# Rotary turn of q and k kept in PSUM, items worked in pairs, and the row normalisation moved to ScalarE

**Profile.** How to read it: one execution, slowest core, us unless ns; L and a number is a source line. 1 busy time by engine, 2 the same in 40 slices (tenths; PEclk the granted TensorE clock), 3 DMA queues, 4 the chain that set the end, 5 groups by cost and what they waited for, 6 DMA issues and landing times. The chain is left out here.

```text
span 4257.6 us, 76504 instructions
## 1 busy us (share of the span) xinstructions
PE 3917.1 (92%) x25948; PEld 1544.1 (36%) x25948; DVE 3355.8 (79%) x5748; ACT 2494.4 (59%) x4666; POOL 349.6 (8%) x401
## 2 busy tenths in 40 slices
PE   8985798878869999999999999999999999998878
PEld 5643465546412222222222222222222222224546
DVE  3248553327989999999999999999999999973416
ACT  1243112202315888888888888888888888885202
POOL 0013310000550000000000000000000000000001
PEclk9997899878958999999999999999999999999879
DMA  3000003350321101101001011011011011002271
GB/s 95 0 0 0 0 0 118 149 208 22 118 52 23 28 9 27 25 11 27 19 17 27 10 26 27 5 31 27 5 30 28 5 27 31 5 9 85 112 282 40
DMA packets 85534, 187.62 MB, mean 44 GB/s; under 512 B 20472, under 2 KB 45592, under 8 KB 82248
## 3 DMA queue, kind: packets, MB, share of 16 engines
q1 hardware_dynamic: 85320, 184.35, 14.3%
HBM read 162.39 MB, written 17.04 MB: 42 GB/s over the span
## 5 line engine op out<-in xcount | busy, mean ns | idle before, releaser
L1733 DVE TENSOR_REDUCE mp<-ps 128x1 f32<-128x512 f32 x4096 | 2539.8, 683 | 48.6 <-PE ps L1619 31.9
L1538 ACT ACTIVATE pb<-ps 128x512 f32<-128x512 f32 x4096 | 2113.1, 604 | 547.8 <-PE ps L1684 547.6
L1619 PE MATMUL ps<-k_high,q_high 64*128 64x512 bf16 x4096 | 1438.3, 388 | 46.1 <-DMA k_high<-qk_parts 35.0
L1684 PE MATMUL ps<-q_high,k_high 64*128 64x512 bf16 x4096 | 1312.5, 379 | 0.0
L1679 PE MATMUL ps<-q_rest,k_rest 35*128 35x512 bf16 x4096 | 1225.4, 380 | 0.0
L1639 PE MATMUL ps<-pb,vst 128*32 128x512 f32 x8200 | 1092.4, 605 | 0.7 <-ACT pb L1538 0.7
L1679 PEld LDWEIGHTS ps<-q_rest,k_rest 35*128 35x128 bf16 x4096 | 305.2, 93 | 990.2 <-ACT pb L1538 839.0
L1619 PEld LDWEIGHTS ps<-k_high,q_high 64*128 64x128 bf16 x4096 | 383.6, 94 | 647.8 <-DVE mp L1733 494.6
L1684 PEld LDWEIGHTS ps<-q_high,k_high 64*128 64x128 bf16 x4096 | 383.1, 95 | 100.0 <-issue 0.3
L243 ACT ACTIVATE hT<-ps,b 128x512 f32<-128x512 f32 x128 | 87.9, 687 | 312.0 <-PE ps L267 312.0
L1639 PEld LDWEIGHTS ps<-pb,vst 128*32 128x32 f32 x8200 | 161.4, 108 | 236.3 <-ACT pb L1538 197.6
(11 more groups left out here) (307 smaller groups left out, 2668.7 us busy)
## 6 DMA issues: line engine op xcount, KB each, us to landing
ring<-in_e_W SPq DMA_DIRECT2D x16, 2048.0 KB, 18.2
ring_again<-in_e_W SPq DMA_DIRECT2D x16, 2048.0 KB, 19.2
ring<-in_e_Wg SPq DMA_DIRECT2D x8, 2048.0 KB, 22.9
k_high<-qk_parts SPq DMA_DIRECT2D x64, 256.0 KB, 4.2
ring_again<-in_e_Wg SPq DMA_DIRECT2D x8, 2048.0 KB, 22.6
qk_parts<-part SPq DMA_DIRECT2D x32, 384.0 KB, 2.6
k_rest<-qk_parts SPq DMA_DIRECT2D x64, 128.0 KB, 6.0
invb<-inverse_sums SPq DMA_DIRECT2D x32, 256.0 KB
```

Source lines behind the costliest of these rows:

```text
L1538: nc.scalar.activation(pb[:, (4 * kt + j) % PRING, :], ps[:, SC + j, :], ACT.Exp).then_inc(sem("exp_done"), 1)
L1619: nc.tensor.matmul(ps[:, bank(slot), :], q_high[rows, b, block:block + P], k_high[rows, b, c:c + CH], start=True, stop=True).then_inc(sem( ...
L1684: nc.tensor.matmul(ps[:, SC + j, :], k_high[r:r + ROW_TILE, b, keys], q_high[r:r + ROW_TILE, b, queries], start=False, stop=True).then_inc ...
L1733: nc.vector.tensor_reduce(mp[:, tile, c:c + 1], ps[:, MB + (k + phase) % MRING, :], AX.X, ALU.max).then_inc(sem("slot_used"), 1)
```

**Starting point.**

- median of three runs: 4259.91 us
- profiled execution, its own time / its span: 4259.39 us / 4257.6 us
- mean granted TensorE clock over the span: 0.944 of full speed
- first item's turn starts on VectorE / last item's sum ends: 1064.13 us / 1195.16 us
- 1064 to 1128 us: PE / DVE / ACT / POOL busy, granted clock: 54.03 / 62.77 / 22.54 / 36.94 us, 0.95
- 1128 to 1192 us: PE / DVE / ACT / POOL busy, granted clock: 39.67 / 62.97 / 25.79 / 37.82 us, 0.85
- first chunk on PE, without waits: q and k / transposes / v: 7.03 us (from 1062.22) / 1.04 us / 3.40 us (15 of 16 recorded)
- a later chunk on PE: transposes / v / q and k: 1.95 us (from 1115.17) / 4.48 us / 7.03 us
- ACT, one chunk: copy of the transposed rows / of v: 1.00 us / 1.01 us
- ACT per item, two conversions: 0.63 us and 0.61 us
- GpSimd's last split operation ends: 1199.27 us

**Reference program.**

```python
x = x + attn(_layernorm(x))          # the stage of this case is the first half of attn
qkv = jnp.einsum('bsd,ed->bse', x, w_qkv)
q, k, v = ...                        # 16 heads of HD = 16
rx1 = x1 * c - x2 * s                # x1, x2: the two halves of a head
rx2 = x1 * s + x2 * c
scores = jnp.einsum('bhsd,bhtd->bhst', q, k) * SCALE
```

**Modification.** Three things change in `project`. The shuffle and the product with the sines write back into the item's PSUM bank and no longer into `tb`; the sum then reads PSUM and `ta`, and the bank goes back to TensorE only after the sum (`rotated`). Two items are worked together: both first products and shuffles, both second products, both sums. And the normalisation of this stage is made by ScalarE as `scale*x + bias`, with `bias = -mean*rstd` computed once for all rows by VectorE.

```diff
+            nmr = sb("p_nmr", [P, TILES], stack=s8)
@@ scalar
+                    def norm(n, par):
+                        for t in range(TPC):
+                            k = n * TPC + t
+                            i = nc.scalar.activation(nbuf[:, par, t:t + 1, :], X[:, ds(k, 1), :], ACT.Identity,
+                                                     bias=nmr[:, ds(k, 1)], scale=rstd[:, ds(k, 1)])
+                        i.then_inc(sem("normed"), 1)
                     def chunk(n, par):
                         turned(n + 1, 1 - par)
+                        norm((n + 2) % NCH, par)
...
-                                act.wait_ge(sem("rotated"), n * ITEMS + m + 1)
+                                act.wait_ge(sem("rotated"), (n + 1) * ITEMS + m + 1)
@@ tensor
-                            pe.wait_ge(sem("banks_read"), n * ITEMS + m + 1)
+                            pe.wait_ge(sem("rotated"), n * ITEMS + m + 1)
@@ vector
-                        dve.wait_ge(sem("transposed"), base + n + 1)
-                        norm_tiles(nbuf[:, par], (n + 2) % NCH).then_inc(sem("normed"), 1)
-                        for m in range(ITEMS):
-                            scale = SCALE if m < 2 else 1.0
-                            dve.wait_ge(sem("qk_done"), n * ITEMS + m + 1)
-                            dve.wait_ge(sem("split_done"), n * ITEMS + m + 1)
-                            steps.add(nc.vector.scalar_tensor_tensor(ta[:, m, :], ps[:, 2 + m, :], scale, rope[:, par, 0, :], ALU.mult, ALU.mult))
-                            nc.vector.stream_shuffle(tb[:, m, :], ps[:, 2 + m, :], [p ^ (HD // 2) for p in range(32)]).then_inc(sem("banks_read"), 1)
-                            dve.wait_ge(sem("banks_read"), (n + 1) * ITEMS + m + 1)
-                            steps.add(nc.vector.scalar_tensor_tensor(tb[:, m, :], tb[:, m, :], scale, rope[:, par, 1, :], ALU.mult, ALU.mult))
-                            steps.wait()
-                            nc.vector.tensor_tensor(ta[:, m, :], ta[:, m, :], tb[:, m, :], ALU.add).then_inc(sem("rotated"), 1)
+                    nc.vector.scalar_tensor_tensor(nmr[:, :], mv[:, :, 0], -1.0, rstd[:, :], ALU.mult, ALU.mult).then_inc(sem("p_nmr_ready"), 1)
+                    def spread(n, par, m):
+                        scale = SCALE if m < 2 else 1.0
+                        dve.wait_ge(sem("qk_done"), n * ITEMS + m + 1)
+                        dve.wait_ge(sem("split_done"), n * ITEMS + m + 1)
+                        steps.add(nc.vector.scalar_tensor_tensor(ta[:, m, :], ps[:, 2 + m, :], scale, rope[:, par, 0, :], ALU.mult, ALU.mult))
+                        steps.add(nc.vector.stream_shuffle(ps[:, 2 + m, :], ps[:, 2 + m, :], [p ^ (HD // 2) for p in range(32)]))
+                    def turned_part(n, par, m):
+                        scale = SCALE if m < 2 else 1.0
+                        dve.wait_ge(sem("rot_step"), n * 3 * ITEMS + m // 2 * 6 + 2 * (m % 2) + 2)
+                        steps.add(nc.vector.scalar_tensor_tensor(ps[:, 2 + m, :], ps[:, 2 + m, :], scale, rope[:, par, 1, :], ALU.mult, ALU.mult))
+                    def join(n, m):
+                        dve.wait_ge(sem("rot_step"), n * 3 * ITEMS + m // 2 * 6 + 5 + m % 2)
+                        nc.vector.tensor_tensor(ta[:, m, :], ps[:, 2 + m, :], ta[:, m, :], ALU.add).then_inc(sem("rotated"), 1)
+                        for m in range(0, ITEMS, 2):
+                            spread(n, par, m)
+                            spread(n, par, m + 1)
+                            turned_part(n, par, m)
+                            turned_part(n, par, m + 1)
+                            join(n, m)
+                            join(n, m + 1)
```

More of the change, by code:

```diff
@@ L1290, in chunk @@
                         if not isinstance(n, int):
-                            sp.wait_ge(sem("rotated"), (n - 1) * ITEMS)
+                            sp.wait_ge(sem("rotated"), n * ITEMS)
                         sp.dma_start(rope[:, par, :, :], A["c_rope"][:, :, ds(n * CH, CH)]).then_inc(sem(f"rope_loaded{par}"), 16)
@@ L1332, in chunk @@
                                 nc.scalar.activation(part[:, m - 1, 1, :], tb[:, m - 1, :], ACT.Copy).then_inc(sem("middle_done"), 1)
+                    act.wait_ge(sem("p_nmr_ready"), 1)
+                    norm(0, 0)
+                    norm(1, 1)
                     turned(0, 0)
@@ L1382, in _ @@
                 def _(dve):
-                    dve.sem_inc(sem("banks_read"), ITEMS)
+                    dve.sem_inc(sem("rotated"), ITEMS)
                     reciprocal_of_root(dve, 4)
                     steps = Steps(dve, sem("rot_step"))
-                    norm_tiles(nbuf[:, 0], 0).then_inc(sem("normed"), 1)
-                    norm_tiles(nbuf[:, 1], 1).then_inc(sem("normed"), 1)
+                    nc.vector.scalar_tensor_tensor(nmr[:, :], mv[:, :, 0], -1.0, rstd[:, :], ALU.mult, ALU.mult).then_inc(sem("p_nmr_ready"), 1)
@@ L1389, in chunk @@
                     def chunk(n, par):
-                        steps.at = n * 2 * ITEMS
-                        dve.wait_ge(sem("transposed"), base + n + 1)
-                        norm_tiles(nbuf[:, par], (n + 2) % NCH).then_inc(sem("normed"), 1)
+                        steps.at = n * 3 * ITEMS
                         dve.wait_ge(sem(f"rope_loaded{par}"), 16 * (n // 2) + 16)
-                        for m in range(ITEMS):
-                            scale = SCALE if m < 2 else 1.0
-                            dve.wait_ge(sem("qk_done"), n * ITEMS + m + 1)
-                            dve.wait_ge(sem("split_done"), n * ITEMS + m + 1)
-                            steps.add(nc.vector.scalar_tensor_tensor(ta[:, m, :], ps[:, 2 + m, :], scale, rope[:, par, 0, :], ALU.mult, ALU.mult))
-                            nc.vector.stream_shuffle(tb[:, m, :], ps[:, 2 + m, :], [p ^ (HD // 2) for p in range(32)]).then_inc(sem("banks_read"), 1)
-                            dve.wait_ge(sem("banks_read"), (n + 1) * ITEMS + m + 1)
-                            steps.add(nc.vector.scalar_tensor_tensor(tb[:, m, :], tb[:, m, :], scale, rope[:, par, 1, :], ALU.mult, ALU.mult))
-                            steps.wait()
-                            nc.vector.tensor_tensor(ta[:, m, :], ta[:, m, :], tb[:, m, :], ALU.add).then_inc(sem("rotated"), 1)
```

**Forecast.** VectorE was taken to bound the stage at 16.73 us a chunk, then TensorE at about 12. The turn, ending near 1076 us plus seven chunks, ends near 1160 against 1195.16: 35 us gained, 4225 us, range 4218 to 4236.

**Outcome.** New time over old: 0.9912, so faster.

The kernel after takes 4220.80 us (median of four runs, 4219.73 to 4222.16) against 4259.01 us before (median of four runs as well): 38.2 us less, ratio 0.9912, 95% interval 0.9899 to 0.9924. The profiled execution took 4221.39 us for a span of 4219.6 us.

A forecast was written before the change was run, and what follows sets the result against it.

The forecast's parts named there:

- VectorE sets the pace before: In `project` before the change: VectorE, busy 62.77 and 62.97 of 64 us, sets the pace at 16.73 us a chunk.
- GpSimd stretches the operations without PSUM: In the turn: GpSimd's splitting stretches VectorE's operations with SBUF operands alone, 1193 and 1096 ns; PSUM readers take 681 and 727.
- the normalisation at four times 610 ns: In each chunk: four normalisation operations of 610 ns leave VectorE, which then needs 11.1 us for the turn.
- the next limit: In the changed stage: TensorE, 11.7 to 13.5 us a chunk, limits next; with its waits about 12 us a chunk.
- The slow transposes and v projection of later chunks: On TensorE in later chunks: these stay slow and raise its need from 11.7 us to up to 13.5 us a chunk.
- The sum: Whole stage: first chunk's turn ends near 1076 us, seven more at 12 us near 1160, against 1195.16: 35 us gained.
- The pairs' later last split: At the end of the stage: working items in pairs makes the last splits end about 0.6 us later.
- the late release of the banks: Between TensorE and VectorE: taking turns costs 18.1 us a chunk instead of 16.7, about 4271 us; slower had chance 0.02.

**Why the prediction was right.**

The main cause: while GpSimd split the items into parts, VectorE's operations with SBUF operands alone were stretched, and VectorE set the pace of the stage. In the kernel before they took from 0.69 us, before GpSimd began, up to 1.40 us for the product with the sines and 1.53 us for the sum. The lines give the lowest, median and highest duration in ns:

```profile
L1402 DVE SCALAR_TENSOR_TENSOR tb<-tb,rope x32: 693/1154/1404, 1065.5 to 1192.4; 128x512 f32<-128x512 f32 x32
L1404 DVE TENSOR_TENSOR ta<-ta,tb x32: 691/1109/1530, 1066.2 to 1193.6; 128x512 f32<-128x512 f32 x32
```

With GpSimd's splitting cut to 32 of 512 columns in the kernel before, and nothing of VectorE's program changed, the mean of the product with the sines fell from 1193 to 726 ns, that of the sum from 1096 to 692 ns, and the kernel from 4258.9 to 4223.8 us, nearly the 4220.8 us of the change. The change reaches the same with GpSimd at full work by giving every step of the turn an operand in PSUM (688 and 679 ns) and taking the normalisation away from VectorE. The Trainium skill, page "SBUF — State Buffer", section "Who interferes with whom", says that a VectorE instruction with two SBUF inputs contends with a GpSimd instruction that reads SBUF, and that one with at most one SBUF input, outside the two-port modes, does not. By that rule the product and the sum should be stretched from SBUF and free from PSUM, and the traces agree: 1193 and 1096 ns against 688 and 679 ns.

Point by point:

- That VectorE sets the pace before was right: busy 62.77 and 62.97 of 64 us, a chunk in 16.73 us. After the change it is busy 39.69 of 48 us and a chunk takes 11.89 us.
- That GpSimd stretches the operations without PSUM was right, by the run with GpSimd's splitting cut and by the run that put the turn back in SBUF: there the product with the sines took 1346 ns and the kernel 4238.6 us, 17.8 us more than with the change.
- Where the gain sits: the PSUM part alone took 4235.0 us, 23.9 us less than before; pairs added to it gave 4232.1 us, 2.9 us less; the normalisation moved as well gave the 4220.8 us, another 11.3 us. The prediction took the normalisation at four times 610 ns, or 2.4 us a chunk. Left on VectorE beside the turn in PSUM and the pairs it cost more, 3.88 us a chunk at a mean of 1031 ns, since three of each four operations then ran beside GpSimd's, in the kernel before one of four. With the normalisation on ScalarE, working the items one by one gave 4222.1 us, a difference within the scatter: the pairs as such are no part of the gain.
- The step that failed is the next limit. The prediction named TensorE at 11.7 to 13.5 us a chunk, with its transposes waiting for ScalarE; it put ScalarE near 9 us a chunk by its sum alone and gave GpSimd no term. With half of the v projection left out, 1.4 us less of TensorE's work in each chunk, the stage from the first item to attention kept its length (112.8 against 113.2 us). The pace is set by a ring of ScalarE and GpSimd: last conversion, two copies, normalisation, first conversion, six split operations, there 11.77 us a round with no gap. In the changed kernel a round takes 11.77 and 12.01 us by turns, and 2.06 us of it are the normalisation that the change moved to ScalarE. No run shortened the ring alone, so this limit is read from the timelines; what a run excludes is TensorE. TensorE's 11.7 us at full clock lie just under the ring's round, so it was by luck that the wrong name gave nearly the right number, 12 us a chunk.
- The slow transposes and v projection of later chunks (1.95 and 4.48 us), by which TensorE was to need up to 13.5 us, did not stay: they took 1.09 and 3.69 us in a stretch in which TensorE was busy 46.02 of 48 us and was granted a mean of 1.00 of its clock. So TensorE stayed below the ring. That its time did not make the chunk's is seen with half of the v projection left out: at granted clocks of 0.96 and 0.86 five of six rounds took the same 11.77 or 11.78 us.
- The sum: the first chunk's turn was to end near 1076 us and seven more at 12 us to end near 1160; measured 1074.07 and 1157.11 us, 11.86 us a chunk. The pairs' later last split was put at 0.6 us; it ends 5.78 us after the last sum instead of 4.11 us, 1.7 us later; with the items one by one in the changed kernel it is 4.98 us, so the pairs' own share is 0.8 us. In all 35 us were forecast, and 38.2 us measured.
- That the late release of the banks makes TensorE and VectorE take turns, at 18.1 us a chunk and 4271 us, did not happen: VectorE waits only about 2 us a chunk for TensorE.

**What to carry to other kernels.**

When VectorE and GpSimd work side by side, sort VectorE's operations by where their operands lie: those with a time well above that of their undisturbed first instance are the ones that meet GpSimd, and an intermediate kept in PSUM takes them out of its way. An operation that stays behind can come to meet GpSimd more often than before, so price it by how many of its instances will run beside GpSimd's, not by its old mean. Before naming the next limit, follow each engine's program order around one period: here TensorE was busy 46.02 of 48 us and was not the limit, while ScalarE (29.30 us) and GpSimd (32.56 us) were far from full and formed a ring with almost no gap.

**What the hardware showed that was not expected.**

- The normalisation, with a single SBUF tile as input, meets GpSimd too. An operation beside which GpSimd has little or nothing to do takes about 0.40 us (0.57 us at most), one that runs wholly beside a split operation about 1.24 us. The mean rose because more of the 28 took over 1.2 us: 7 in the kernel before (610 ns), 14 with the turn in PSUM alone (860 ns), 21 with the pairs as well (1031 ns), none with GpSimd cut to 32 columns (408 ns). The Trainium skill, page "SBUF — State Buffer", section "Who interferes with whom", says that this kind of operation can enter a mode that uses both ports, when its operands meet that mode's conditions, and can then contend with GpSimd. The traces agree that it is stretched; no run here shows which mode it was in. The lowest, median and highest duration in ns, in the kernel before, with the turn in PSUM alone, and with the pairs as well:

```profile
L148 DVE TENSOR_SCALAR p_nbuf<-X,mv,rstd x28: 399/402/1240, 1078.0 to 1179.3; 128x256 f32 x28
L148 DVE TENSOR_SCALAR p_nbuf<-X,mv,rstd x28: 400/905/1320, 1073.1 to 1158.6; 128x256 f32 x28
L148 DVE TENSOR_SCALAR p_nbuf<-X,mv,rstd x28: 398/1241/1249, 1074.6 to 1157.8; 128x256 f32 x28
```

- The stretch goes both ways: GpSimd's second split operation took 1397 ns beside the turn in SBUF (the kernel before) and 1157 ns beside the turn in PSUM (the kernel after).
- ScalarE's normalisation takes 2.06 us for four tiles, more than the 1.76 us (four of 0.44 us) that its durations at 512 and 1024 columns led to.
